# Cross-attention kernel: V products of a pair of key tiles issued as one group of 512 query columns behind both score tiles

**Profiler page.** The page is one execution under the profiler, slowest core; times in us unless marked ns, Lnnn a source line. Parts: engine busy times, 40 slices in busy tenths (PEclk is TensorE's granted clock), DMA queues, the critical chain, the costliest instruction groups (busy, mean ns, idle before and its releaser), DMA issues.

```text
span 1169.4 us, 25317 instructions
## 1 busy us (share of the span) xinstructions
PE 1081.5 (92%) x10344; PEld 376.4 (32%) x10344; DVE 1007.0 (86%) x1101; ACT 945.8 (81%) x1741; POOL 100.4 (9%) x175
## 2 busy tenths in 40 slices
PE   3876799999999999999999999999999999997997
PEld 1432122322232323232323232323232322344455
DVE  7878999999999999999999999999999995204343
ACT  3441599999999999999999999999999999874510
POOL 4681000000000000000000000000000000000132
PEclk9887699999999999999999999999999999997999
DMA  6333005110101010101010101010101000100000
GB/s 184 87 98 97 17 17 91 33 46 17 45 18 45 17 46 17 46 17 46 17 45 18 45 18 45 17 46 17 48 18 51 20 23 2 41 1 1 0 1 18
DMA packets 43123, 43.19 MB, mean 37 GB/s; under 512 B 23467, under 2 KB 35493, under 8 KB 42879
## 3 DMA queue, kind: packets, MB, share of 16 engines
q1 hardware_dynamic: 41703, 41.10, 13.4%
q10 hardware_dynamic: 1304, 0.48, 0.3%
HBM read 32.70 MB, written 8.45 MB: 35 GB/s over the span
## 4 chain that ended last, share of the span: by engine, by line
DVE 69%; PE 19%; issue 3%; ACT 3%; SPq 2%; POOL 2%; ACTq 1%; DMA 0%; POOLq 0%; DVEq 0%
DVE space L838 65%; PE AC L1184 5%; PE PS L1171 3%; ACT probs L677 2%; PE PS L1345 2%; PE PS L1106 2%; PE PS L1301 1%; PE PS L1357 1%; PE PS L1367 1%; POOL space L488 1%; SPq L300 1%; SPq L312 1%; DVE space L772 1%; DVE bn L778 0%; ACTq L576 0%
## 5 line engine op out<-in xcount | busy, mean ns | idle before, releaser
L838 DVE TENSOR_REDUCE space<-PS 128x2 f32<-128x984 f32 (+1 forms) x832 | 914.5, 1176 | 19.1 <-PE PS L1106 18.8
L677 ACT ACTIVATE probs<-PS 128x512 f32<-128x512 f32 x1600 | 864.7, 597 | 55.6 <-PE PS L1171 43.9
L1184 PE MATMUL AC<-probs,v_head 128*32 128x256 f32 x6400 | 508.5, 392 | 2.5 <-ACT probs L677 0.6
L1106 PE MATMUL PS<-k_op,q_max 64*128 64x492 bf16 (+1 forms) x1664 | 320.9, 379 | 36.4 <-DVE space L838 22.9
L1171 PE MATMUL PS<-q_exp,k_op 64*128 64x512 bf16 x1600 | 324.2, 389 | 9.5 <-ACT probs L677 9.4
L1184 PEld LDWEIGHTS AC<-probs,v_head 128*32 128x32 f32 x6400 | 128.1, 108 | 255.1 <-issue 140.0
L1171 PEld LDWEIGHTS PS<-q_exp,k_op 64*128 64x128 bf16 x1600 | 80.8, 93 | 341.7 <-ACT probs L677 317.3
L1106 PEld LDWEIGHTS PS<-k_op,q_max 64*128 64x128 bf16 x1664 | 95.4, 109 | 96.5 <-DVE space L838 53.6
L519 POOL TENSOR_TENSOR mparts_all<-negmax,zero 128x8 bf16<-128x8 f32 x16 | 3.2, 200 | 650.6 <-DVE negmax L847 650.6
L721 ACT ACTIVATE k_op<-k_op 128x512 f32<-128x512 f32 x16 | 10.1, 630 | 43.3 <-DVE k_op L1007 43.3
L1007 DVE TENSOR_TENSOR k_op<-PS,space 128x1024 f32<-128x1024 f32 x16 | 19.5, 1222 | 29.0 <-PE PS L1345 29.0
(11 more groups left out here) (177 smaller groups left out, 389.8 us busy)
## 6 DMA issues: line engine op xcount, KB each, us to landing
k_op<-k_parts SPq DMA_DIRECT2D x30, 312.0 KB
k_op<-k_parts SPq DMA_DIRECT2D x30, 192.0 KB
k_parts<-space SPq DMA_DIRECT2D x36, 128.0 KB, 2.4
k_op<-k_parts SPq DMA_DIRECT2D x30, 96.0 KB
q_parts<-space SPq DMA_DIRECT2D x7, 256.0 KB, 3.2
q_max<-q_parts SPq DMA_DIRECT2D x32, 56.0 KB
q_exp<-q_parts SPq DMA_DIRECT2D x32, 56.0 KB
space<-in_ctx SPq DMA_DIRECT2D x1, 1632.0 KB, 11.3
```

What stands on the lines that cost most here:

```text
L677: s.activation(probs[:, j % PR, hf * HALF:(hf + 1) * HALF], ST[:, st_bank(h, j, hf), :], ACT.Exp).then_inc(exp_done, 1)
L838: v.tensor_reduce(blockmax_v[par][:, c, kb, :], MU[:, u % 2 * 2:u % 2 * 2 + 2, 0:w], axis=AX.X, op=ALU.max).then_inc(mx_done, 1)
L1106: ins = p.matmul(MU[:, u % 2 * 2 + g, 0:w], q_max[par][rows, :].rearrange("r (p c) -> r c p", c=TA // 2)[:, c, :], k_op[par][rows, n0:n0 + ...
L1184: ins = p.matmul(AC[32 * q:32 * q + VW, c0:c1], v_head[par][:, j, :], probs[:, j % PR, hf * HALF + c0:hf * HALF + c1], start=(k == 0 and p ...
```

**Old kernel.**

- time, median of 3 runs: 1172.51 us (1171.99 to 1172.69)
- the profiled execution: its time, its span: 1171.17 us, 1169.4 us
- TensorE matmuls busy: 1081.5 us (92%), 10344 instructions
- VectorE busy: 1007.0 us (86%)
- ScalarE busy: 945.8 us (81%)
- maximum reductions, line 838: 832, 914.5 us busy
- exponentials, line 677: 1600, 864.7 us busy, mean 597 ns
- V products, line 1184: 6400 instructions, 508.5 us busy
- scores, line 1171: 1600 instructions, 324.2 us busy
- maximum units, line 1106: 1664 instructions, 320.9 us busy
- granted TensorE clock, mean: 0.966

**Computes.**

```python
q = (xn @ q_w + q_b).reshape(B, T, H, dh)      # T = 1024, H = 16, dh = 8
k = (xfn @ k_w + k_b).reshape(B, N, H, dh)     # N = 6404
v = (xfn @ v_w + v_b).reshape(B, N, H, dh)
att = jnp.einsum('bthd,bnhd->btnh', q, k) / np.float32(np.sqrt(dh))
w = jax.nn.softmax(att, axis=2)
y = jnp.einsum('btnh,bnhd->bthd', w, v).reshape(B, T, D)
```

**Change tried.** In each pair the V products of the pair before were issued in two parts of 256 query columns, the first between the two score tiles (each followed by its maximum unit), the second behind both; in pair 1 of each head both parts stood behind. Now one group of 512 columns stands behind both score tiles and both maximum units in every pair. What the group waits for, the exponentials of its pair, is unchanged.

```diff
-            def v_products(par, h, k, part):
+            def v_products(par, h, k):
 
-                if k == 0 and part == 0:
+                if k == 0:
                     pe.wait_ge(vh_ready, h + 1)
                     pe.wait_ge(acc_free, h + 1)
-                if part == 0:
-                    pe.wait_ge(exp_done, h * NE + 4 * k + 4)
-                c0, c1 = part * (HALF // 2), (part + 1) * (HALF // 2)
+                pe.wait_ge(exp_done, h * NE + 4 * k + 4)
                 for q in range(4):
                     j, hf = 2 * k + q // 2, q % 2
-                    ins = p.matmul(AC[32 * q:32 * q + VW, c0:c1], v_head[par][:, j, :],
-                                   probs[:, j % PR, hf * HALF + c0:hf * HALF + c1],
-                                   start=(k == 0 and part == 0), stop=(k == PAIRS - 1), skip_group_check=True)
-                if part == 1:
-                    ins.then_inc(pv_done, 1)
+                    ins = p.matmul(AC[32 * q:32 * q + VW, :], v_head[par][:, j, :],
+                                   probs[:, j % PR, hf * HALF:(hf + 1) * HALF],
+                                   start=(k == 0), stop=(k == PAIRS - 1))
+                ins.then_inc(pv_done, 1)
...
                 for k in range(PAIRS):
                     scores(par, h, 2 * k)
                     some(2 * k)
-                    if k != 1:
-                        before(k, 0)
                     scores(par, h, 2 * k + 1)
                     some(2 * k + 1)
-                    if k == 1:
-                        before(k, 0)
-                    before(k, 1)
+                    before(k)
```

More of the change, by code:

```diff
@@ L1245, in some, with before @@
                         at += 1
-                def before(k, part):
+                def before(k):
                     if k >= 1:
-                        v_products(par, h, k - 1, part)
+                        v_products(par, h, k - 1)
                     elif carried:
-                        v_products(1 - par, h - 1, PAIRS - 1, part)
+                        v_products(1 - par, h - 1, PAIRS - 1)
                 for k in range(PAIRS):
@@ L1255, in head @@
                     some(2 * k)
-                    if k != 1:
-                        before(k, 0)
                     scores(par, h, 2 * k + 1)
                     some(2 * k + 1)
-                    if k == 1:
-                        before(k, 0)
-                    before(k, 1)
+                    before(k)
                 if not next_max:
-                    for part in range(2):
-                        v_products(par, h, PAIRS - 1, part)
+                    v_products(par, h, PAIRS - 1)
             head(0, 0, True, True, carried=False)
```

**Forecast.** VectorE's reductions set the old pace; a ring of 2.5 us a pair would replace it, adding 5.1 us a head, 77 us over 15 heads, plus 3 in the last: 1172.5 + 80, about 1250 us, range 1206 to 1276.

**Outcome.** Change in run time: +12.1%.

| | before | after |
|---|---|---|
| median time | 1172.25 us (1170.64 to 1172.69, 4 runs) | 1310.62 us (1309.1 to 1323.82, 4 runs) |
| ratio | | 1.1208, 95% interval 1.1135 to 1.1281 |
| profiled execution: time, span | 1171.17 us, 1169.4 us | 1311.68 us, 1310.0 us |
| TensorE / VectorE / ScalarE busy | 1081.5 / 1007.0 / 945.8 us | 1128.0 / 1036.4 / 909.8 us |
| from the first to the last final reduction of a head (line 847) | 119.10 to 978.54 us | 120.47 to 1113.07 us |

The kernel is 12% slower. Of the 140.6 us that the span grew, (1113.07 - 120.47) - (978.54 - 119.10) = 133.2 us lie in the stretch that computes heads with maximum units (15 steps from one final reduction to the next, 8.9 us each), 6.1 us behind it and 1.4 us ahead of it. The granted clock was 0.99 in that stretch in both kernels, so it isn't the clock.

What follows compares the result with a forecast made beforehand.

Steps and rivals of the forecast that it cites:

- The direction and the ring: Every pair: exponential, score matmul, maximum unit, whole V, next scores outgrow the two reductions' 2.2 us; slower, chance 0.90.
- What VectorE could give back: VectorE in heads 0 to 14: only 0.22 us of idle time a head, 3 us in all.
- the sum of the ring: Each pair with maximum units: the ring's terms add to 2.5 to 2.6 us, against 2.1 with a half V.
- The term that was too small: TensorE in each pair: scores to maximum unit 0.23 us, then maximum unit to V 0.21 to 0.30 us.
- The next scores until the exponential starts: End of each pair's ring, after V: 0.39 us until the next scores land.
- The low end: Lower value of the ring's sum for a pair, 2.5 us, used for the forecast time.
- The upper bound of 1276 us: Top of the range for the whole kernel's time, 1206 to 1276 us around 1250 us.
- The pairs with an extra unit: Counted among a head's 25 pairs at 2.5 us each, 62.5 us, with no term of their own.
- The last head: Without maximum units, at 2.13 us a pair by ScalarE: a ring of about 2.25 us, 3 us more.
- hardly slacker than VectorE: ScalarE in heads 0 to 14: four exponentials a pair at about 0.55 us each, fed from three score banks.
- The way to the other side: Whole V group takes at most 0.85 us, ring stays at VectorE's pace, about 1169 us; chance of faster 0.05.

**Why the prediction was wrong in its size, and what was right.**

**The main cause.** The kernel became 12% slower (1310.62 us from 1172.25) because the V products of a pair, moved whole behind both score tiles, hold TensorE for 1.00 us at a time with no scores for ScalarE. With three score banks a ring closes: an exponential (0.60 us) frees a bank, 0.05 later the second score matmul of a tile starts, V 0.52 later behind the maximum unit, the next scores 1.00 later, and the next exponential 0.42 later: 2.60 us a pair. Before, with V in two separate halves of 0.57 us, the same sum is 2.17 us (an estimate from these terms), and a pair took 2.2 us, the pace of two maximum reductions. With both halves of 256 columns, one behind the other, at the new place, the kernel took 1311.23 us; with only 256 columns of V at the new place, the rest left out, it took 1159.06 us. With all the work of the changed kernel, but one score matmul of the next pair issued ahead of V, it took 1261.24 us. So it is the uninterrupted length of V in the ring of scores and exponentials, neither the width of a matmul nor the place alone.

**The direction and the ring: right.** The prediction said that the ring would grow past the two reductions that it had been hidden under, and that VectorE had next to nothing to give back. Both held: the critical chain goes round the ring pair after pair and leaves it only at the two maximum units of a head that are extra; with VectorE's reductions halved the period stayed at 2.60 us (1287.94 us in all). What VectorE could give back was 0.5 us a head, not the 0.22 of the prediction: with V halved, so that nothing held VectorE up, a head took 56.87 us, against 57.38 before, as TensorE's own 1.10 us a tile had been as long as a reduction.

**The step that failed, the sum of the ring: mis-sized, 0.1 us a pair.** The prediction had 2.5 to 2.6 us a pair and went on with 2.5; measured is 2.60. The term that was too small is the one from the second score matmul to V, taken as 0.44 to 0.53: from start to start it is 0.52 us in 23 of 25 pairs, and about 1.1 in the two with an extra maximum unit. The next scores until the exponential starts took 0.42 us, where 0.39 stood. The low end mixes two ways of counting. The 0.23 us from scores to maximum unit run from start to start; the 0.21 us from maximum unit to V are a piece of the critical chain of the kernel before, which counts only from the end of the score matmul's record of 0.39 us. At that very place the timeline of the kernel before has V 0.52 us behind the start of the score matmul, and the whole turn of the ring took 2.63 us there. The 0.1 us stand 25 times in each of 15 heads, some 38 us of the 61 us by which the time was missed. The upper bound of 1276 us was too low for the prediction's own sum: at its 2.6 us a pair a head is 65.0 us, 7.6 more than before, and the time about 1290 us.

The Trainium skill, on the page TensorEngine Tiling (Array Packing), section Key Properties, says that a change of tiling mode drains TensorE. The trace is in line with it: in the changed kernel a score matmul starts 0.21 us after the start of a maximum unit (704.44 and 704.23 us; both use 64 rows and 128 columns of the array), while in the kernel before V (128 rows and 32 columns) starts 0.30 us after the start of a maximum unit (601.17 and 600.87 us). V is also fp32 where the others are bf16, so the runs don't show that all of the 0.09 us is the change of mode.

**The pairs with an extra unit: left out, 1.4 us a head, 21 us in all.** The prediction multiplied the ring by 25 and added nothing. But a head has 52 maximum units for 50 tiles, and where an extra one stands behind another, it waits for a reduction of 1.20 us, with V behind it. Before, such a wait cost little, as VectorE was busy all the while and set the pace; once the ring sets it, the wait is added. One such pair was 0.61 us longer, the other, in which the sums are also copied, 0.81 us. With the reductions halved a head was 0.9 us shorter.

Together: 25 x 2.60 + 1.4 = 66.4 us a head, 9.0 over the 57.4 of before. Measured are 8.9 on average over 15 heads, 133.2 us in all. The last head, for which 3 us more were forecast, accounts for the 6.1 us behind them: its turn is 2.39 us, where 2.25 had been worked out and 2.13 was measured before. There V starts 0.32 us after the score matmul ahead of it.

**ScalarE: misread, without weight for the sum.** The prediction called it hardly slacker than VectorE, at 0.55 us an exponential. That was the pace of the kernel. Where four run back to back, they take 2.06 us, (2.06 - 0.60) / 3 = 0.49 us apart, so ScalarE has 0.53 us of idle time in each pair of the changed kernel.

The Trainium skill, on the page Perfetto Trace Analysis, section Optimization Strategy, says that one gap repeating for a stretch, on the engine that should be saturated, can mean that there isn't enough SBUF or PSUM for the next tile. The trace agrees in part: ScalarE's gap of 0.53 us repeats in each pair, and in the ring ahead of it a score matmul waits for one of three score banks. But TensorE's order is as much its cause: with the same banks and one score matmul issued ahead of V the gap was 0.33 us. Whether a fourth score bank would close it was not tried; the kernel has all eight PSUM banks in use.

**The way to the other side.** The prediction's rival, a whole group of 0.85 us and a ring under VectorE's pace, needed an undivided group to be shorter than two halves one behind the other. It isn't: both took 1.00 us. Undivided it saves 0.14 us a pair against two separate halves of 0.57 us, and the ring costs 0.4 us a pair.

**What to carry to other kernels.**

Before work on an in-order engine is merged into one block, add up the ring that the block will stand in, from the release of a buffer to the next use of it, and compare it with the pace of the engine that sets the time; here 0.43 us more in a ring that had some 0.03 us to spare (2.17 against 2.20) cost 12%. A ring is multiplied by its number of turns, so each term wants the value that it has in the steady rhythm, counted from start to start, and iterations that carry extra work are counted by themselves. When every engine waits for another and none is full, look for the ring in the chain of waits, and shorten it by moving a producer of the buffer ahead of the block: one score matmul issued earlier brought 49 of the 138 us back, with the same work.

**What the runs showed of the hardware that was not expected.**

- Eight fp32 matmul instructions of 512 columns and sixteen of 256 columns in the same four column groups hold TensorE equally long, 1.00 us, though the latter have twice the weight loads. The extra loads are hidden but for 0.005 us a pair: a head took 66.51 us with them, 66.38 without.
- A reduction of 984 elements follows another after 1.09 us (52 in 56.78 us) though its record says 1.18 us, and exponentials with records of 0.60 us start 0.49 us apart. Records of neighbours overlap; pace is read from starts.
- The kernel with one score matmul issued ahead of V took 1250.86 us at a mean granted clock of 0.966 and 1265.46 us at 0.955. In the slower execution, from 1060 to 1096 us, TensorE was busy for 31.3 of 36 us at a clock of 1.00 (2.4 GHz) and a pair took 2.39 us. From 1135 to 1153 us, in the later part of the last head, the clock was 0.51, close to the lower level of 1.2 GHz, and a pair took 3.69 us. What lowered it in this execution, the runs don't tell.
